# Graph attention on one core: a transposition between two value tiles, and the values product ahead of the transposes

## The chip, the cores and the metric

One core of one Trainium2 chip runs the whole program. The metric is the device time of one execution in microseconds (us). Engines are named TensorE (PE, its weight loads PEld), VectorE (DVE), ScalarE (ACT), GpSimd (POOL) and SyncE (SP).

## The reference, cut to what matters

1250 nodes with 512 features go through four layers of sparse attention and an MLP, and then through two relational graph layers. The edges are turned into a dense 1250 x 1250 table first, so that each attention layer is a dense one with a score bias. For a layer:

```
y = cond_layer_norm(x)
q = (y @ wq + bq) * Dh ** -0.5        # 4 heads of 128
k = y @ wk + bk
v = y @ wv + bv
scores = q . k + bias(edges)          # per head, 1250 x 1250
attn = softmax(scores)
x = x + (attn @ v) @ wo + bo
y = cond_layer_norm(x)
x = x + relu(y @ m_w1 + m_b1) @ m_w2 + m_b2
```

Every product of 32-bit numbers is done as three products of a high and a low part (hi x hi, hi x lo, lo x hi), so nearly each matrix has a `_hi` and a `_lo` tile: ScalarE copies the high part out of PSUM, and VectorE then subtracts it from the same PSUM bank for the low part.

## The kernel before, in words

The 1250 nodes are 10 tiles of T = 125, taken as NP = 5 pairs of W = 250. Each engine has its own program, written out by hand in order; an engine works strictly in that order, and semaphores (`wait`, `then_inc`) join the programs. `a` is the half of a pair, `p` the pair, `lay` the layer.

**Keys, queries, values of a layer** (TensorE from L999, ScalarE from L1413, VectorE from L1905). For each pair TensorE does: modulation products for the next pair (`attention_mods`, L862), four groups of key products (L929, L930, L933), four of query products, the transposition of the next pair's first half (`attention_transposed`, L869), the two value tiles (`value_rows`, L943 to L949, 13 products each), and the transposition of the next pair's second half. ScalarE copies the transposed tile to `yT_hi` (`yT_high`, L1347) and the value tile to `v_hi` (L1413); VectorE makes `yT_lo` (L1795) and `v_lo` (L1887). The next pair's key products wait for `yT_hi` of both halves. The fifth pair's value tiles are done inside the first head.

**The heads.** `i` runs over 20 steps, a head of a pair each, and `a` over the two halves of a pair; `u = 2 * i + a`. The order of each engine in a half step, around the change:
- TensorE (loop of L1080): `scores(i, a)` (L1041, nine products into PSUM banks 0 to 2), `turn(i - 1, a)` (L1055, ten transposes of `prob` into banks 3 to 5), `values(i - 2, a)` (L1069, fifteen products, one half of a head's values product, into bank 6 or 7).
- VectorE (loop of L1994): `masking` (L1963, adds the bias, takes the row maximum, and so frees the score banks), in the second half `q_low` (L1882) for the next head, `pT_low` (L1982, L1985) of the step before, in the last three steps' first half a piece of `wo_low` (L1990), `inverse` (L1974, L1976).
- ScalarE: `pT_high` (L1463, L1465), `exponentials` (L1448), `normalise_rest` (L1454), in the first half `q_high` (L1404), after the second half `head_out` (L1472), the copy of a finished head.
- GpSimd: normalises 1000 of 1254 columns of `prob` (L782) once the inverse is there.

`scores` waits for the masking one half step before, and at the first half of a head for `q_lo` too; `turn` waits for the normalised `prob` and for `pT_lo` of the half step before, which frees its banks; `values` waits for both halves' `pT_lo`. The score banks and the transposition banks exist once each.

Of the kernel before, what the change touches and what calls it, by code (L numbers as in the profile page):

```python
# [7 lines left out]
def gnn_kernel(nc, x_in, src, dst, edge_type, noise,  # L8
# [14 lines left out]
    NP = N // W  # L23
# [30 lines left out]
    with ctx:  # L54
# [77 lines left out]
        yT_hi, yT_lo = [], []  # L132
# [187 lines left out]
        def wait(eng, s, where, i):  # L320
            eng.wait_ge(s.sem, value(s, where, i))
# [150 lines left out]
        def attention_y(p, a):  # L472

            return 2 * (p - 1) + a
# [315 lines left out]
        def _(pe):  # L790
# [90 lines left out]
            def attention_transposed(lay, p, a):  # L881

                if p == 1:
                    if lay:
                        wait(pe, x_done, lay - 1, 2 * NP - 2 + a)
                else:
                    wait(pe, yT_lo_done, lay, attention_y(p, a) - 2)
                transposed(lay, attention_y(p, a), a, yt[p % 2], 2)
# [102 lines left out]
            for lay in range(LAYERS):  # L991
                last = lay + 1 == LAYERS

                def value_rows(p, a):
                    qkv_bank_free(pe, v_lo_done, 2 * p + a, lay)
                    rows(qkv_bank(v_lo_done, 2 * p + a), a, yT_hi[p % 2], yT_lo[p % 2], wv_hi, wv_lo,
                         bv3).then_inc(v_ps.sem, 1)

                for p in range(NP):  # L999
                    s = p % 2  # L1000
                    if p + 1 < NP:
                        attention_mods(lay, p + 1, 0)
                    wait(pe, yT_hi_done, lay, attention_y(p, 1))

                    def lo_ready():
                        wait(pe, yT_lo_done, lay, attention_y(p, 1))

                    if p == 0:
                        wait(pe, w_lo_done, *qkv_weight(lay, "k"))
                    for c in range(4):  # L1010
                        qkv_bank_free(pe, k_lo_done, 4 * p + c, lay)
                        columns(qkv_bank(k_lo_done, 4 * p + c), c, wk_hi, wk_lo, yT_hi[s], yT_lo[s],
                                lo_ready).then_inc(k_ps.sem, 1)
                    if p + 1 < NP:
                        attention_mods(lay, p + 1, 1)
                    if p == 0:
                        wait(pe, w_lo_done, *qkv_weight(lay, "q"))
                    for c in range(4):
                        qkv_bank_free(pe, q_done, 4 * p + c, lay)
                        columns(qkv_bank(q_done, 4 * p + c), c, wq_hi, wq_lo, yT_hi[s], yT_lo[s],  # L1020
                                lo_ready).then_inc(q_ps.sem, 1)
                    if p + 1 < NP:
                        attention_transposed(lay, p + 1, 0)
                    if p == 0:
                        wait(pe, w_lo_done, *qkv_weight(lay, "v"))
                        wait(pe, bv_ready, lay, 0)
                    if p + 1 < NP:
                        for a in range(2):
                            value_rows(p, a)
                        attention_transposed(lay, p + 1, 1)  # L1030

                def scores(i, a):

# [25 lines left out]
                def values(i, half):  # L1059

                    h, s = i % 4, i % 2
                    if half == 0:
                        wait(pe, pT_lo_done, lay, 2 * i + 1)
                        if i >= 2:
                            wait(pe, o_done, lay, i - 2)
                    f = slice(128 * h, 128 * (h + 1))
                    for k in range(5 * half, 5 * half + 5):
                        for x, (v_t, p_t) in enumerate(((v_hi, pT_hi[s]), (v_hi, pT_lo[s]), (v_lo, pT_hi[s]))):
                            g = pe.matmul(PS[:, 6 + s, 0:W], v_t[:, k, f], p_t[:, k, :],  # L1069
                                          start=(k == 0 and x == 0), stop=(k == NT - 1 and x == 2))  # L1070
                    if half:
                        g.then_inc(o_ps.sem, 1)
# [6 lines left out]
                for i in range(4 * NP):  # L1079
                    for a in range(2):  # L1080
                        if i == a == 0:
                            qkv_bank_free(pe, v_lo_done, 2 * (NP - 1), lay)
                            last_value_rows(0, (0, 1), None)
                        scores(i, a)
                        if i == 0 and a == 0:
                            last_value_rows(0, (2, 3), bv3).then_inc(v_ps.sem, 1)
                        elif i == 0:
                            value_rows(NP - 1, a)
                        if i >= 1:
                            turn(i - 1, a)  # L1090
                        if i >= 2:
                            values(i - 2, a)


                def out_proj(p, a):
# [16 lines left out]
                def second_layer(p):  # L1112
# [3 lines left out]
                    for a in range(2):  # L1116
# [2 lines left out]
                             lambda k: wait(pe, h_lo_done, lay, 4 * p + k) if a == 0 and k < 4 else None)\  # L1119
                            .then_inc(w2_ps.sem, 1)  # L1120

                turn(4 * NP - 1, 0)
                values(4 * NP - 2, 0)
                wait(pe, w_lo_done, lay, 3)
# [101 lines left out]
        def _(act):  # L1226
# [169 lines left out]
            for lay in range(LAYERS):  # L1396
# [19 lines left out]
                for p in range(NP):  # L1416
                    cols = slice(W * p, W * (p + 1))
                    if lay == p == 0:
                        act.wait_ge(adj_stored[0], 32 * 4)
                    for c in range(4):  # L1420
                        wait(act, k_ps, lay, 4 * p + c)
                        act.activation(k_hi[:, c, cols], PS[:, qkv_bank(k_lo_done, 4 * p + c), 0:W],
                                       ACT.Identity, bias=cols_all[:, 0, H * lay + c:H * lay + c + 1]).then_inc(k_hi_done.sem, 1)
                    if lay == p == 0:
                        act.wait_ge(sbias_stored[3], 32 * SBIAS_TILES[3])
                    for c in range(4):
                        wait(act, q_ps, lay, 4 * p + c)
                        act.activation(q_raw[:, c, cols], PS[:, qkv_bank(q_done, 4 * p + c), 0:W],
                                       ACT.Identity, bias=cols_all[:, 1, H * lay + c:H * lay + c + 1], scale=SCALE)\
                            .then_inc(q_done.sem, 1)  # L1430
                    if p + 1 == NP:
                        q_high(0)
                        q_high(1)
                    for a in range(2):
                        if p + 1 < NP and a == 0:
                            if p >= 1:
                                wait(act, v_ps, lay, 2 * p - 1)
                            yT_high(lay, attention_y(p + 1, 0), 0, yT_hi[(p + 1) % 2], 2)
                        if p + 1 < NP:
                            value_high(p, a)  # L1440
                    if p + 1 < NP:
                        yT_high(lay, attention_y(p + 1, 1), 1, yT_hi[(p + 1) % 2], 2)


                def exponentials(i, a):
# [38 lines left out]
                for i in range(4 * NP):  # L1484
                    for a in range(2):
                        if i >= 1:
                            pT_high(i - 1, a)
                        if i == 0:
                            value_high(NP - 1, a)
                        exponentials(i, a)  # L1490
                        normalise_rest(i, a)
                        if a == 0 and 2 <= i + 1 < 4 * NP:
                            q_high(i + 1)
                    if i >= 2:
                        head_out(i - 2)
                    if i >= 4 * NP - 4:
                        k = i - (4 * NP - 4)
                        if k == 0:
                            wait(act, w_in[0], *(("setup", 1) if lay == 0 else (lay - 1, 1)))
                            wait(act, masked, lay, 8 * NP - 9)  # L1500
                        act.activation(wo_hi[:, k, :], wo_raw[:, k, :], ACT.Copy).then_inc(w_hi_done.sem, 1)


                o_high(0)
                pT_high(4 * NP - 1, 0)
                o_high(1)
                pT_high(4 * NP - 1, 1)
# [83 lines left out]
        def _(v):  # L1591
# [284 lines left out]
            for lay in range(LAYERS):  # L1876
# [27 lines left out]
                for p in range(NP):  # L1904
# [34 lines left out]
                        q_low(1)  # L1939
                    if 1 <= p < NP - 1:  # L1940
                        wait(v, v_ps, lay, 2 * p - 1)
                    if p + 1 < NP:
                        attention_yT_low(p + 1, 0)
                    for a in range(2):
                        if lay and (p, a) in ((0, 1), (1, 1), (2, 1)):
                            wait(v, x_stored[p + 2], lay, -1)
                        if p + 1 < NP:
                            value_low(p, a)
                    if p + 1 < NP:
                        attention_yT_low(p + 1, 1)  # L1950


                def masking(i, a):
# [245 lines left out]
```

## Time and profile before

| | |
|---|---|
| median of 3 runs | 2277.64 us (2276.08 to 2279.65) |
| profiled execution, first to last instruction | 2277.0 us (its time beyond this span is not given) |
| TensorE busy | 2186.6 us, 96% |
| VectorE busy | 1553.6 us, 68% |
| ScalarE busy | 1111.7 us, 49% |
| GpSimd busy | 533.6 us, 23% |
| mean granted TensorE clock | 0.992 |

Busy times overlap. A TensorE product is pipelined: its length in the profile is longer than the distance to the start of the next one, so start times tell more than lengths. In a timeline row the columns are start, length, engine, line, operation, output and inputs, shapes and count; in brackets stands the idle time of that engine before it, and what ended it.

### The profile page before, as it was taken

Reading aid. Unit: us, or ns where it says so; the run is one execution under the profiler, and the core shown is the slowest. Engines: PE = TensorE matmul, PEld = TensorE weight load, DVE = VectorE, ACT = ScalarE, POOL = GpSimd, SP = SyncE. Lnnn points to the kernel's source line nnn. Section 1 sums busy time; section 2 is a strip of 40 time slices with the busy share of each in tenths; the row PEclk is TensorE's granted clock in tenths of the full one; section 3 lists DMA queues with packets and bytes.
Section 4 is the critical chain, followed back from the end, with each engine's and each line's share of the span. In section 5 each row is a group of like instructions: output and inputs, shape, how many; then the busy total and the mean of one; then the engine's idle time right before and its main releaser. Section 6 shows DMA issues by size and latency. Waiting matters only on the chain.

```text
span 2277.0 us, 36720 instructions
## 1 busy us (share of the span) xinstructions
PE 2186.6 (96%) x13912; PEld 1907.4 (84%) x13912; DVE 1553.6 (68%) x3347; ACT 1111.7 (49%) x1808; POOL 533.6 (23%) x399
## 2 busy tenths in 40 slices
PE   4999989999999999999999999999999999999998
PEld 1665678899988899988989998898999887877887
DVE  9999995577875467787547787753778773253243
ACT  6166653577633367753336775233777343231321
POOL 4000000366400046630005662000666100000000
PEclk9899999999999999999999999999999999999999
DMA  8997871210230020031111103111110431162034
GB/s 252 306 274 241 253 255 49 64 34 23 72 95 29 20 67 24 23 111 62 33 32 46 45 1 111 65 29 34 43 46 2 137 84 21 21 113 34 1 73 107
DMA packets 137379, 189.59 MB, mean 83 GB/s; under 512 B 61285, under 2 KB 61733, under 8 KB 137211
## 3 DMA queue, kind: packets, MB, share of 16 engines
q1 hardware_dynamic: 133208, 180.48, 28.7%
q10 hardware_dynamic: 4003, 6.79, 0.9%
q8 instruction: 114, 1.87, 0.4%
q14 instruction: 54, 0.44, 0.1%
HBM read 155.16 MB, written 32.07 MB: 82 GB/s over the span
## 4 chain that ended last, share of the span: by engine, by line
PE 83%; DVE 11%; ACT 3%; issue 2%; DVEq 1%; POOL 0%; ACTq 0%; POOLq 0%
PE PS L1069 12%; PE PS L1041 12%; PE PS L1055 7%; PE PS L943 7%; PE PS L945 6%; PE PS L944 6%; PE PS L929 5%; PE PS L933 5%; PE PS L930 5%; PE PS L1207 4%; PE PS L1217 4%; PE PS L850 3%; PE PS L801 2%; PE PS L862 1%; PE PS L949 1%
## 5 line engine op out<-in xcount | busy, mean ns | idle before, releaser
L782 POOL TENSOR_SCALAR prob<-prob,inv_den 125x1000 f32<-125x1000 f32 x160 | 444.3, 2777 | 0.0
L1963 DVE CUSTOM_DVE_ANT_0 prob<-PS,sbias 125x1254 f32<-125x1254 f32 x160 | 233.6, 1460 | 57.3 <-issue 57.3
L770 POOL TENSOR_TENSOR rstd<-var_eps,neg_half 125x2 f32<-125x2 f32 x45 | 34.7, 770 | 949.8 <-DVE var_eps L1611 949.8
L1982 DVE TENSOR_TENSOR pT_lo<-PS,pT_hi 125x1000 fp32r<-125x1000 f32 x160 | 192.0, 1200 | 83.1 <-ACT pT_hi L1465 82.1
L1069 PE MATMUL PS<-pT_hi,v_hi 125*128 125x250 f32 x800 | 236.5, 296 | 0.0
L1069 PE MATMUL PS<-pT_lo,v_hi 125*128 125x250 f32 x800 | 224.4, 280 | 0.0
L1069 PE MATMUL PS<-pT_hi,v_lo 125*128 125x250 f32 x800 | 223.0, 279 | 0.0
L1448 ACT ACTIVATE prob<-prob,neg_max 125x1254 f32<-125x1254 f32 x160 | 215.3, 1346 | 0.0
L1463 ACT ACTIVATE pT_hi<-PS 125x1000 fp32r<-125x1000 f32 x160 | 161.9, 1012 | 100.0 <-PE PS L1055 98.8
L1055 PEld LDWEIGHTS PS<-ident,prob 125*125 125x125 f32 x1600 | 198.5, 189 | 11.3 <-POOL prob L782 5.7
L1055 PE MATMUL PS<-ident,prob 125*125 125x125 f32 x1600 | 201.4, 273 | 6.2 <-DVE pT_lo L1985 5.7
L1069 PEld LDWEIGHTS PS<-pT_lo,v_hi 125*128 125x128 f32 x800 | 152.2, 190 | 0.2
L1069 PEld LDWEIGHTS PS<-pT_hi,v_hi 125*128 125x128 f32 x800 | 151.9, 190 | 0.2
L1069 PEld LDWEIGHTS PS<-pT_hi,v_lo 125*128 125x128 f32 x800 | 151.5, 189 | 0.0
L850 PEld LDWEIGHTS PS<-src_hot,dst_hot 128*125 128x125 bf16 x588 | 100.4, 196 | 59.2 <-DVE src_hot L1729 53.7
L1341 ACT ACTIVATE count_add<-PS 125x1254 int16<-125x1254 f32 x98 | 118.4, 1215 | 62.3 <-PE PS L850 57.3
L850 PE MATMUL PS<-src_hot,dst_hot 128*125 128x418 bf16 x588 | 129.5, 358 | 3.2 <-DVE src_hot L1729 3.0
L1525 ACT ACTIVATE hT_lo_raw<-PS,cols_all 128x250 f32<-128x250 f32 x80 | 37.6, 470 | 192.3 <-PE PS L933 192.3
L1041 PE MATMUL PS<-k_hi,q_hi 128*125 128x418 f32 x480 | 119.6, 357 | 7.8 <-DVE row_max L1963 4.1
L1454 ACT ACTIVATE prob<-prob,inv_den 125x250 f32<-125x250 f32 x160 | 80.7, 505 | 92.7 <-DVE inv_den L1976 92.7
L781 POOL TENSOR_TENSOR pool_slot<-pool_slot 1x1 f32<-1x1 f32 x160 | 29.3, 183 | 391.8 <-DVE inv_den L1976 391.8
L1041 PE MATMUL PS<-k_lo,q_hi 128*125 128x418 f32 x480 | 117.9, 354 | 0.0
(337 smaller groups left out, 5577.0 us busy)
## 6 DMA issues: line engine op xcount, KB each, us to landing
basis_t<-in_L_gnn_basis_dram SPq DMA_DIRECT2D x320, 192.0 KB, 4.5
sbias<-score_bias SPq DMA_DIRECT2D x40, 548.6 KB
adj<-adj SPq DMA_DIRECT2D x20, 546.9 KB
w_lo_raw<-in_L_gnn_m_w_dram SPq DMA_DIRECT2D x8, 1024.0 KB, 6.4
score_bias<-biases SPq DMA_DIRECT2D x10, 548.6 KB
adj<-count SPq DMA_DIRECT2D x10, 546.9 KB
xc<-x_lat SPq DMA_DIRECT2D x12, 448.0 KB
x_first<-x_lat SPq DMA_DIRECT2D x10, 448.0 KB
```

What stands on the lines that cost most here:

```text
L782: pool.tensor_scalar(prob[u % 3][:, 0:SPLIT], prob[u % 3][:, 0:SPLIT], inv_den[0:T, u % 4:u % 4 + 1], None, ALU.mult)\
L850: g = pe.matmul(PS[0:T, 3 * b + j, 0:SB], dst_hot[n // 2 % 2][:, 0:T, 2 * b + h], src_hot[b][:, h, SB * j:SB * (j + 1)], start=(h == 0), s ...
L943: pe.matmul(o, x_hi[:, k, n], w_hi[:, k, :], start=(k == 0), stop=False)
L944: pe.matmul(o, x_hi[:, k, n], w_lo[:, k, :], start=False, stop=False)
L945: g = pe.matmul(o, x_lo[:, k, n], w_hi[:, k, :], start=False, stop=(row3 is None and k == 3))
L1041: g = pe.matmul(PS[0:T, j, 0:SB], q_t[:, h, n], k_t[:, h, SB * j:SB * (j + 1)], start=(x == 0), stop=(x == 2))
L1055: g = pe.transpose(PS[0:T, 3 + k // 4, T * (k % 4):T * (k % 4 + 1)], prob[u % 3][:, T * k:T * (k + 1)], ident[0:T, 0:T])
L1069: g = pe.matmul(PS[:, 6 + s, 0:W], v_t[:, k, f], p_t[:, k, :], start=(k == 0 and x == 0), stop=(k == NT - 1 and x == 2))
L1448: act.activation(prob[u % 3][:], prob[u % 3][:], ACT.Exp, bias=neg_max[0:T, u % 4:u % 4 + 1], accum_out=den[0:T, u % 4:u % 4 + 1]).then_in ...
L1463: act.activation(pT_hi[i % 2][:, 0:8, n].rearrange("p (b c) t -> p b c t", b=2), PS[0:T, 3:5, 0:4 * T].rearrange("p b (c t) -> p b c t", c ...
L1963: v.tensor_tensor_reduce(prob[u % 3][:].rearrange("p (j s) -> p j s", j=3), PS[0:T, 0:3, 0:SB], sbias[p % 2][a][:].rearrange("p (j s) -> p ...
L1982: v.tensor_tensor(pT_lo[i % 2][:, 0:8, n].rearrange("p (b c) t -> p b c t", b=2), PS[0:T, 3:5, 0:4 * T].rearrange("p b (c t) -> p b c t", ...
```

## The change

On TensorE the second transposition of the next pair moves between the two value tiles, and the copies and subtractions of ScalarE and VectorE follow the new order. In the loop over heads, `values` moves half a head later and stands ahead of `turn`; the last piece runs behind the loop. `head_out` moves into the first half of the following step.

```diff
                     if p + 1 < NP:
-                        for a in range(2):
-                            value_rows(p, a)
+                        value_rows(p, 0)
                         attention_transposed(lay, p + 1, 1)
+                        value_rows(p, 1)
...
+                        if a == 0 and i >= 3:
+                            values(i - 3, 1)
+                        if a == 1 and i >= 2:
+                            values(i - 2, 0)
                         if i >= 1:
                             turn(i - 1, a)
-                        if i >= 2:
-                            values(i - 2, a)
...
+                values(4 * NP - 3, 1)
                 turn(4 * NP - 1, 0)
                 values(4 * NP - 2, 0)
...
-                    for a in range(2):
-                        if p + 1 < NP and a == 0:
-                            if p >= 1:
-                                wait(act, v_ps, lay, 2 * p - 1)
-                            yT_high(lay, attention_y(p + 1, 0), 0, yT_hi[(p + 1) % 2], 2)
-                        if p + 1 < NP:
+                    if p + 1 < NP:
+                        if p >= 1:
+                            wait(act, v_ps, lay, 2 * p - 1)
+                        for a in range(2):
+                            yT_high(lay, attention_y(p + 1, a), a, yT_hi[(p + 1) % 2], 2)
                             value_high(p, a)
-                    if p + 1 < NP:
-                        yT_high(lay, attention_y(p + 1, 1), 1, yT_hi[(p + 1) % 2], 2)
...
                         if a == 0 and 2 <= i + 1 < 4 * NP:
                             q_high(i + 1)
-                    if i >= 2:
-                        head_out(i - 2)
+                        if a == 0 and i >= 3:
+                            head_out(i - 3)
...
                 o_high(0)
+                head_out(4 * NP - 3)
                 pT_high(4 * NP - 1, 0)
...
-                    if p + 1 < NP:
-                        attention_yT_low(p + 1, 0)
                     for a in range(2):
+                        if p + 1 < NP:
+                            attention_yT_low(p + 1, a)
                         if lay and (p, a) in ((0, 1), (1, 1), (2, 1)):
                             wait(v, x_stored[p + 2], lay, -1)
                         if p + 1 < NP:
                             value_low(p, a)
-                    if p + 1 < NP:
-                        attention_yT_low(p + 1, 1)
```

## Rows read from the trace of the kernel before

**Rows 1.** The page: engines' busy time with share and instructions, and GpSimd's costliest group.

```profile
PE 2186.6 (96%) x13912; PEld 1907.4 (84%) x13912; DVE 1553.6 (68%) x3347; ACT 1111.7 (49%) x1808; POOL 533.6 (23%) x399
...
L782 POOL TENSOR_SCALAR prob<-prob,inv_den 125x1000 f32<-125x1000 f32 x160 | 444.3, 2777 | 0.0
```

**Rows 2.** Stretches, the first layer's heads: stretch, length, busy per engine, clock, DMA.

```profile
420.00:621.00 201.00, 196.47 (x1407) 189.86 (x1406) 155.42 (x400) 144.27 (x251) 118.41 (x81) 1.00 0.13 39
```

**Rows 3.** TensorE's waits over the span: us in total, times, longest.

```profile
PE PS L929 <- ACT yT_hi L1347: 6.2, 16, 0.7
...
PE PS L1041 <- DVE row_max L1963: 4.1, 5, 1.1
PE PS L1041 <- DVE q_lo L1882: 3.5, 4, 0.9
```

**Rows 4.** Timeline of two pair boundaries in the second layer, several engines.

```profile
755.50 0.39 PE L949 MATMUL PS<-bv,ones_r 128*125 128x512 f32 x1
755.74 0.59 PE L869 MATMUL PS<-ident,yt 125*128 125x125 f32 x4
755.93 0.60 ACT L1413 ACTIVATE v_hi<-PS 125x512 fp32r<-125x512 f32 x1 [2.44 <-PE PS L949]
...
756.40 0.40 PE L862 MATMUL PS<-bias_mod,cond 96*125 96x512 f32 x1
756.43 0.58 ACT L1347 ACTIVATE yT_hi<-PS 128x500 fp32r<-128x500 f32 x1
...
757.06 0.38 PE L929 MATMUL PS<-yT_hi,wk_hi 128*128 128x250 f32 x1 [0.27 <-ACT yT_hi L1347]
...
794.93 0.59 PE L869 MATMUL PS<-ident,yt 125*128 125x125 f32 x4
...
796.26 0.38 PE L929 MATMUL PS<-yT_hi,wk_hi 128*128 128x250 f32 x1 [0.74 <-ACT yT_hi L1347]
```

**Rows 5.** Timeline of one steady head of the first layer, several engines.

```profile
502.99 0.74 PE L1041 MATMUL PS<-k_hi,q_hi 128*125 128x418 f32 x3
...
504.72 1.25 PE L1055 MATMUL PS<-ident,prob 125*125 125x125 f32 x10
...
505.73 0.37 PE L1069 MATMUL PS<-pT_hi,v_hi 125*128 125x250 f32 x1
...
506.01 1.01 ACT L1463 ACTIVATE pT_hi<-PS 125x1000 fp32r<-125x1000 f32 x1 [0.68 <-PE PS L1055]
...
507.32 1.20 DVE L1982 TENSOR_TENSOR pT_lo<-PS,pT_hi 125x1000 fp32r<-125x1000 f32 x1 [0.67 <-ACT pT_hi L1465]
...
507.59 0.74 PE L1041 MATMUL PS<-k_hi,q_hi 128*125 128x418 f32 x3
...
508.95 0.16 DVE L1976 TENSOR_TENSOR inv_den<-inv_den,has_edge 125x1 f32<-125x1 f32 x1
...
509.51 1.46 DVE L1963 CUSTOM_DVE_ANT_0 prob<-PS,sbias 125x1254 f32<-125x1254 f32 x1 [0.40 <-issue]
...
511.14 0.41 DVE L1882 TENSOR_TENSOR q_lo<-q_raw,q_hi 128x250 fp32r<-128x250 f32 x1
...
512.15 0.35 PE L1041 MATMUL PS<-k_hi,q_hi 128*125 128x418 f32 x1
```

**Rows 6.** Timeline of the second and third head of the first layer.

```profile
436.31 1.32 PE L1055 MATMUL PS<-ident,prob 125*125 125x125 f32 x10 [0.50 <-DVE pT_lo L1985]
...
437.81 0.08 DVE L1963 DVE_READ_ACCUMULATOR2_ANT row_max<- 125x1 f32 x1
...
438.05 0.41 DVE L1882 TENSOR_TENSOR q_lo<-q_raw,q_hi 128x250 fp32r<-128x250 f32 x1
438.52 0.84 PE L1041 MATMUL PS<-k_hi,q_hi 128*125 128x418 f32 x3 [0.89 <-DVE q_lo L1882]
...
440.61 0.16 DVE L1976 TENSOR_TENSOR inv_den<-inv_den,has_edge 125x1 f32<-125x1 f32 x1
...
440.76 1.47 DVE L1963 CUSTOM_DVE_ANT_0 prob<-PS,sbias 125x1254 f32<-125x1254 f32 x1
```

**Rows 7.** Timeline of the end of the first layer's heads.

```profile
600.22 0.68 DVE L1990 TENSOR_TENSOR wo_lo<-wo_lo_raw,wo_hi 128x512 fp32r<-128x512 f32 x1
...
605.03 1.32 PE L1055 MATMUL PS<-ident,prob 125*125 125x125 f32 x10 [1.26 <-DVE pT_lo L1985]
```

## The prediction

> **What bounds the kernel now.** I read the page first: TensorE is busy 2186.6 of 2277.0 us [rows 1], so nearly every microsecond by which TensorE waits longer or less shows in the time. Then the stretches: one layer's attention heads take 201 us, 196.47 of them with TensorE busy, at the full granted clock (1.00, the 2.4 GHz level) [rows 2]. There are four such layers. Then the waits of TensorE: in the layers they are few. The products of the next pair's keys wait for `yT_hi` 6.2 us in all, the scores wait 4.1 us for the masking's `row_max` and 3.5 us for `q_lo` [rows 3]. So the change has little to win, and the question is what its new order makes late. For that I read the timeline of one pair boundary [rows 4], of one head in steady state [rows 5] and of the first heads of a layer, where the queues still wait for each other [rows 6].
>
> The profiled execution has a span of 2277.0 us, and its time beyond that is not given; it stands 0.6 us under the median of the timed runs, 2277.64. I put the sum on the median.
>
> **Part 1: the value tiles and the transposition.** Today the second half's transposition stands behind both value tiles. ScalarE then copies a value tile (755.93, 0.60) and only after it `yT_hi` (756.43, 0.58); the key product that needs it starts at 757.06, though the modulation products ahead of it would have let it start at 756.40 + 0.24 = 756.64 (such products start 0.24 apart: 755.50, 755.74): 0.42 us lost [rows 4]. The first pair of a layer follows other work and has no such loss; pairs 2 to 4 do, 12 times: 5.0 us. Pair 5 has no modulation products as cover: its key product starts 796.26 - 794.93 = 1.33 us behind the transposes, which take 0.59 to their end, 0.16 of it usually overlapped (0.40 long, 0.24 apart): 0.90 lost [rows 4], 4 times, 3.6 us. With the transposition a value tile earlier (13 products of 0.24 us, 3.1 us), ScalarE has `yT_hi` ready behind it before the second value tile ends. The value evacuations change places with the transposed tiles on ScalarE and VectorE, but none is needed before the third group of key products of the next pair. Gain: 5.0 + 3.6 = 8.6 us; bounds 5 (if one of the two kinds stays) and 8.6, since it can't give more than what is waited; the list of waits has 6.2 of it as idle time [rows 3].
>
> **Part 2: the values product ahead of the transposes.** The work is the same, with no DMA in it and nothing moved past the queues of SP or GpSimd. TensorE's order in half a head goes from scores, transposes, values to scores, values, transposes. So each transposition starts later behind its scores by one values half: 507.59 - 505.73 = 1.86 us [rows 5]. VectorE's order is not changed: masking, (in the second half of a head) `q_lo`, `pT_lo`, inverse, then the next masking. Here lies the cost: VectorE waits for the later `pT_hi` with the next masking queued behind it, and TensorE's next scores wait for that masking.
>
> The slack of today: masking waits 0.40 us for the scores after the inverse is done (509.51, idle 0.40), and `q_lo` ends at 511.55 where the next head's scores start at 512.15; less the 0.06 that a start takes (438.46 to 438.52) that is 0.54. Together 0.94 us [rows 5, 6]. The shift is 1.86, so 0.92 us a head cannot be hidden.
>
> The same as a loop, from one transposition to that of the same half a head later:
> - scores to transposes in the new order: 1.73 for the scores (504.72 - 502.99) and 1.86 for the values, 3.59. The values' first product is longer today because it follows transposes; in the new order the scores' first one pays that instead, so I leave the sum as it is [rows 5]
> - transposes to `pT_hi` 1.29 (506.01 - 504.72), to `pT_lo` 1.31, to the end of the inverse 1.79 (507.32 to 509.11) [rows 5]
> - the masking starts as the inverse ends (440.76 against 440.77) and takes 1.47; from the end of its accumulator read (437.89) to the end of `q_lo` (438.46) and the scores (438.52) it is 0.63 [rows 6]
>
> Sum: 3.59 + 1.29 + 1.31 + 1.79 - 0.01 + 1.47 + 0.63 = 10.07 us, where a head now takes 512.15 - 502.99 = 9.16 [rows 5]. Low end 9.98 (the longer first product, some 0.09, hidden in the wait), high end 10.17 (0.10 more for scores that have waited: three products take 0.84 at 438.52 and 0.74 at 502.99) [rows 5, 6]. I take 10.07, +0.91 a head, because both ways of working it out meet there. The other half's link is shorter, since its scores need no `q_lo`; once the first half is late, its scores come with slack. The loop binds from the fourth head to the nineteenth, 16 a layer, 64 in all: 64 x 0.91 = 58.2 us.
>
> Added to it, by layer:
> - In the eighteenth and nineteenth head a piece of `wo_lo` stands between `pT_lo` and the inverse, 0.68 us [rows 7]: inside the slack today, then in the loop. 2 x 0.68 = 1.4; between 0 and that, and I take all of it, as VectorE works in order.
> - The edges: one values half leaves the third head and is done behind the loop. That adds 1.8 at the end. At the start it gives back less than its 1.86, for the scores that follow then wait for a masking that ends only at 442.23, and the next for `q_lo` [rows 6]. Net between 0 and 1.9; I take the middle, 0.9.
> - Behind the loop the wait of the last transposes for `pT_lo` (1.26) [rows 7] stays: before as after, one values half lies between them. ScalarE's copy of a head comes behind `oT_hi` there rather than ahead of it: a small gain at most, once a layer, taken as zero.
>
> Four layers: 4 x 2.3 = 9.2 us.
>
> Costed at nothing: ScalarE's copy of a finished head, half a head earlier beside `q_hi`, hidden by the wait for the next transposes (if that is gone, `pT_hi` is late by a few tenths: the last rival). GpSimd's normalising (2.78 us) [rows 1] starts as late as the inverse, but the transposition that reads it is a whole head behind and ends up later by as much. `values` finds its `pT_lo` ready half a head longer than now.
>
> Sum: 58.2 + 9.2 - 8.6 = +58.8 us: 2277.64 + 58.8 = 2336.4. With the ends (64 x 0.09 = 5.8 to either side; `wo_lo` and edges -9.2 and +4; part 1 less by up to 3.6) the forecast's own range is 2321 to 2350.
>
> **The rivals.**
> - *Only the odd link counts* (0.07): if `q_lo` does not stand in the loop, the scores need the masking alone; bounded below by nothing behind its end in place of 0.63, and above by that; I take the 0.06 of a start, 9.50 a head. 64 x 0.34 + 9.2 - 8.6 = +22: 2300. The `q_lo` wait at 438.52 (0.89 us) [rows 6] speaks against it.
> - *Faster* (0.05): the slack covers the whole shift and only part 1 is left: 2277.64 - 8.6 = 2269.0. It happens if the loop closes within 9.16 us, that is if VectorE reaches the next masking 0.91 us sooner than the rows have it. For it: over the page VectorE is busy only 68% [rows 1] and could run sooner. Against: its order ties the masking to the late `pT_lo`, and at 440.76 masking starts within 0.01 us of the inverse's end [rows 6].
> - *The clock falls* (0.03): the stretch with the first heads' waits of 0.50 and 0.89 us runs at 1.00 throughout [rows 2, 6], so waits of this size alone did not lower it. If one head in ten ran at the 1.2 GHz level, TensorE's 9.16 us would double there: 6.4 x 9.16 = 59 us more, 2395. The Trainium skill ("TensorE: Matmul & The Clock Gate", section "A second HAM failure mode: psum-queue depth-cycling") tells of a kernel whose short, frequent pauses between groups of products made the clock swing; by that rule this rival would come true, and the trace of before does not agree.
> - A further 0.05 for a wait that I do not see (ScalarE late for `pT_hi`, say: each 0.1 us in the loop is 6.4 us), slower still, 2350 to 2390.
>
> **How the numbers follow.** The forecast has 0.80, within it about 0.76 inside its own range. To hold 8 in 10 the range reaches down to the `q_lo` rival: 2300 to 2350. A measurement here can tell about 0.2%, 4.6 us. Slower: the forecast, the first, third and last rival, 0.94 (0.80 + 0.07 + 0.03 + 0.05, less 0.01 for cases that meet the bound); same 0.02, faster 0.04 (of the rival's 0.05, with 0.01 for a part 1 that gives little).
>
> **What the changed profile would show.** Key products no longer wait for `yT_hi`. In a steady head: scores of the first half waiting about 0.9 us for `q_lo`, some 64 times; masking starting at the inverse's end with no idle time in the first half; a head of 10.1 us; VectorE's idle time ahead of `pT_lo`. Granted clock 1.00. I am wrong if heads stay at 9.16, if the wait is named for anything but `q_lo` or `row_max`, or if transposes wait for `normed`.

## The result, and the profile after

The changed kernel takes 2333.07 us (median of 4 runs, 2331.58 to 2334.89) against 2278.64 (4 runs, 2276.08 to 2281.28): ratio 1.0245, 95% interval 1.023 to 1.0259, 54.4 us slower. The span of the profiled execution is 2329.8 us against 2277.0.

The page of the changed kernel, engines' busy time, the chain that ended last by engine, and the group of VectorE's maskings:

```profile
PE 2192.3 (94%) x13912; PEld 1903.2 (82%) x13912; DVE 1554.3 (67%) x3347; ACT 1111.4 (48%) x1808; POOL 533.6 (23%) x399
...
PE 69%; DVE 21%; ACT 6%; issue 3%; DMA 1%; DVEq 1%; SPq 0%; POOL 0%; ACTq 0%
...
L1962 DVE CUSTOM_DVE_ANT_0 prob<-PS,sbias 125x1254 f32<-125x1254 f32 x160 | 234.3, 1464 | 8.0 <-issue 7.7
```

The same two lines of the kernel before:

```profile
PE 83%; DVE 11%; ACT 3%; issue 2%; DVEq 1%; POOL 0%; ACTq 0%; POOLq 0%
...
L1963 DVE CUSTOM_DVE_ANT_0 prob<-PS,sbias 125x1254 f32<-125x1254 f32 x160 | 233.6, 1460 | 57.3 <-issue 57.3
```

The busy times have hardly moved from [rows 1]: the same instructions take the same time. What moved is the chain: 21% of it now runs through VectorE (11% before). VectorE sat idle 57.3 us in all ahead of the maskings before, and 8.0 now. The page names no releaser there ("issue"); in the timeline of before the idle time ends as the scores do (the last three products of the scores run from 508.73 to 509.46, masking starts at 509.51). So VectorE no longer waits for TensorE's scores; TensorE waits for VectorE.

TensorE's waits in the changed kernel (us in total, times, longest):

```profile
PE PS L1041 <- DVE q_lo L1883: 51.4, 68, 1.3
...
PE PS L1041 <- DVE row_max L1962: 5.7, 9, 1.1
PE PS L1055 <- DVE pT_lo L1984: 5.6, 5, 1.3
```

Against [rows 3]: the key products' wait for `yT_hi` (6.2 us, 16 times) is gone from the list, and the scores' wait for `q_lo` has grown from 3.5 us, 4 times, to 51.4 us, 68 times: the 64 heads of the prediction and the 4 that were there.

One steady head of the changed kernel, from the timeline, to be laid beside [rows 5]:

```profile
503.01 1.47 DVE L1962 CUSTOM_DVE_ANT_0 prob<-PS,sbias 125x1254 f32<-125x1254 f32 x1
...
504.65 0.41 DVE L1883 TENSOR_TENSOR q_lo<-q_raw,q_hi 128x250 fp32r<-128x250 f32 x1
505.11 0.84 PE L1041 MATMUL PS<-k_hi,q_hi 128*125 128x418 f32 x3 [0.72 <-DVE q_lo L1883]
...
508.68 1.25 PE L1055 MATMUL PS<-ident,prob 125*125 125x125 f32 x10
...
509.69 0.82 PE L1041 MATMUL PS<-k_hi,q_hi 128*125 128x418 f32 x3
509.97 1.01 ACT L1463 ACTIVATE pT_hi<-PS 125x1000 fp32r<-125x1000 f32 x1 [1.91 <-PE PS L1055]
...
511.28 1.20 DVE L1981 TENSOR_TENSOR pT_lo<-PS,pT_hi 125x1000 fp32r<-125x1000 f32 x1 [2.04 <-ACT pT_hi L1465]
...
512.91 0.16 DVE L1975 TENSOR_TENSOR inv_den<-inv_den,has_edge 125x1 f32<-125x1 f32 x1
...
513.06 1.47 DVE L1962 CUSTOM_DVE_ANT_0 prob<-PS,sbias 125x1254 f32<-125x1254 f32 x1
...
513.25 1.25 PE L1055 MATMUL PS<-ident,prob 125*125 125x125 f32 x10
...
515.16 0.84 PE L1041 MATMUL PS<-k_hi,q_hi 128*125 128x418 f32 x3 [0.66 <-DVE q_lo L1883]
```

Every link can be read off. Scores at 505.11, transposes at 508.68: 3.57. `pT_hi` 1.29 later, `pT_lo` 1.31 on, the inverse's end at 513.07, and masking at 513.06 at once; 2.10 behind it the next head's scores, at 515.16. The first rows show this last link in detail: masking 503.01, `q_lo` done at 505.06, scores at 505.11. The wait in brackets is 0.66 to 0.72 where the prediction had about 0.9, because the bracket counts from the modelled end of the transposes: from start to start the scores follow the transposes by 1.91 (513.25 to 515.16), and by 1.01 where nothing is waited for (508.68 to 509.69), which is 0.90 more. VectorE stands idle for 2.04 us ahead of `pT_lo` while TensorE later waits for VectorE: the two wait for each other in turn. Two later starts of a head give its length:

```profile
525.23 0.84 PE L1041 MATMUL PS<-k_hi,q_hi 128*125 128x418 f32 x3 [0.68 <-DVE q_lo L1883]
...
535.29 0.84 PE L1041 MATMUL PS<-k_hi,q_hi 128*125 128x418 f32 x3 [0.66 <-DVE q_lo L1883]
```

10.06 us, where it was 9.16.

The pair boundary, to be laid beside [rows 4]:

```profile
747.51 0.59 PE L869 MATMUL PS<-ident,yt 125*128 125x125 f32 x4
747.71 0.60 ACT L1416 ACTIVATE v_hi<-PS 125x512 fp32r<-125x512 f32 x1 [2.43 <-PE PS L949]
748.21 0.59 ACT L1350 ACTIVATE yT_hi<-PS 128x500 fp32r<-128x500 f32 x1
...
751.21 0.40 PE L862 MATMUL PS<-bias_mod,cond 96*125 96x512 f32 x1
...
751.45 0.28 PE L929 MATMUL PS<-yT_hi,wk_hi 128*128 128x250 f32 x1
```

The copy of the value tile still stands ahead of `yT_hi`, but `yT_hi` is there at 748.80, while the second value tile runs; the key product follows its neighbour by 0.24 and waits for nothing.

Where the 54.4 us come from, by start times in the two traces, per layer: the heads from the fourth to the start of the twentieth take 162.26 us (444.72 to 606.98) in place of 146.32 (448.12 to 594.44), +15.9; the third head 8.69 in place of 9.60, -0.9; from the twentieth head's first scores to its last-but-two transposition 8.14 in place of 6.32, +1.8; from the first key product of the next layer to its first scores 88.6 in place of 91.2, -2.5. Sum +14.3, times four 57.3. The last stretch of the program, the relational layers, which the change does not touch, took 400.7 us in this profile and 405.4 in that of before; with it the sum comes to 52.6, and the two spans differ by 52.8. What of the 2.9 us between 57.3 and the 54.4 of the medians belongs where, single profiles can't tell.

### The profile page after: what moved, and what is told of

It reads as the page before. It is cut to its first block, busy times and chain, and to the rows that moved or that the text cites. A ratio compares the mean times of both kernels' runs of the same rounds, so it can differ in the third digit from the quotient of the medians.

```text
span 2329.8 us, 36720 instructions
## 1 busy us (share of the span) xinstructions
PE 2192.3 (94%) x13912; PEld 1903.2 (82%) x13912; DVE 1554.3 (67%) x3347; ACT 1111.4 (48%) x1808; POOL 533.6 (23%) x399
## 4 chain that ended last, share of the span: by engine, by line
PE 69%; DVE 21%; ACT 6%; issue 3%; DMA 1%; DVEq 1%; SPq 0%; POOL 0%; ACTq 0%
PE PS L1041 7%; PE PS L1069 7%; PE PS L943 6%; PE PS L945 6%; PE PS L944 6%; PE PS L933 4%; PE PS L929 4%; PE PS L930 4%; DVE prob L1962 4%; PE PS L1055 4%; PE PS L1210 4%; PE PS L1220 4%; DVE pT_lo L1981 4%; PE PS L850 4%; ACT pT_hi L1463 3%
## 5 line engine op out<-in xcount | busy, mean ns | idle before, releaser
L1069 PE MATMUL PS<-pT_hi,v_hi 125*128 125x250 f32 x800 | 224.3, 280 | 0.0
L1055 PEld LDWEIGHTS PS<-ident,prob 125*125 125x125 f32 x1600 | 188.1, 188 | 10.0 <-POOL prob L782 5.7
L1041 PE MATMUL PS<-k_hi,q_hi 128*125 128x418 f32 x480 | 131.9, 383 | 57.3 <-DVE q_lo L1883 51.4
L1041 PEld LDWEIGHTS PS<-k_hi,q_hi 128*125 128x125 f32 x480 | 77.3, 186 | 76.9 <-DVE q_lo L1883 66.5
```

Of the source, the lines that this page charges most:

```text
L1041: g = pe.matmul(PS[0:T, j, 0:SB], q_t[:, h, n], k_t[:, h, SB * j:SB * (j + 1)], start=(x == 0), stop=(x == 2))
L1055: g = pe.transpose(PS[0:T, 3 + k // 4, T * (k % 4):T * (k % 4 + 1)], prob[u % 3][:, T * k:T * (k + 1)], ident[0:T, 0:T])
```

## The experiments

Each was run beside the kernel before; the ratio is to that.

**1. The first part alone.**

```diff
-                        for a in range(2):
-                            value_rows(p, a)
+                        value_rows(p, 0)
                         attention_transposed(lay, p + 1, 1)
+                        value_rows(p, 1)
```

(and the matching order of copies; the heads as before)

> The kernel before with the first part of the change alone (second transposition between the two value tiles, copies in the same order); the heads as before. If the two parts act independently, as I hold: 2.5 us less a layer, as the two traces show between the end of the MLP and the first scores (39.13 and 52.05 us before, 38.17 and 50.5 after), so 10 us less, about 2268.6, ratio 0.9956, and no wait of key products for yT_hi. Rival: the gain in the key and value stage was only shifted, and comes back as a longer start of the heads; then within 3 us of 2278.6.

2266.34 us (5 runs), ratio 0.9946 (0.9933 to 0.996), 11.8 us less. The stretch from the next layer's first key product to its first scores is 88.6 us as in the change, the heads are those of before (146.32), and no wait for `yT_hi` is left. The gain is real, stands by itself, and is not given back. This kernel is faster than both.

**2. The second part alone.** The change's loop over heads, its end and `head_out`, with the key and value stage of before.

> The kernel before with the second part alone (values half a head on and ahead of the transposes). By the loop over VectorE: +16.8 us a layer as the two traces have it (15.9 in the heads from the fourth on, 0.9 at the edges), +67 in all, 2346, ratio 1.0295; steady heads 10.06 us; TensorE waiting for q_lo about 51 us in all. Rival, that the parts act on each other (the later value copies delay the first head's scores): less than 2340 or more than 2352.

2344.65 us (4 runs), ratio 1.0293 (1.0277 to 1.0309), 66.5 us more. Its waits of TensorE:

```profile
PE PS L1041 <- DVE q_lo L1886: 51.5, 68, 1.3
...
PE PS L929 <- ACT yT_hi L1350: 6.2, 16, 0.7
```

Both are there side by side, the new wait and the old one. -11.8 and +66.5 make +54.7, the whole change 54.4: within the intervals, some 3 us to either side of each part, the parts don't act on each other.

**3. Take one link out of the loop.** The changed kernel with the next head's queries split half a head sooner.

```diff
-                        if a == 0 and 2 <= i + 1 < 4 * NP:
-                            q_high(i + 1)
+                        if a == 1 and i + 2 < 4 * NP:
+                            q_high(i + 2)
...
-                        if a == 1 and 2 <= i + 1 < 4 * NP:
+                        if a == 0 and 2 <= i + 1 < 4 * NP:
                             q_low(i + 1)
```

> The changed kernel with the split of the next head's queries moved half a head ahead on ScalarE and VectorE, so that q_lo no longer stands between the second half's masking and the next scores. If q_lo is a link of the loop: the scores then need the masking alone, 0.48 us sooner (0.63 less 0.15), heads of 9.59 us in place of 10.06, 64 x 0.47 = 30 us less, 2303; waits move from q_lo to row_max and now stand in both halves. If q_lo is only the last of several things that end together (rival), heads stay at 10.0 and the time at 2333. If VectorE is simply short of time: no gain either.

2299.61 us (4 runs), ratio 1.0092 (1.0077 to 1.0108): 33 us less than the change. Starts of three successive scores products, the first and the third of the same half of a head:

```profile
520.59 0.81 PE L1041 MATMUL PS<-k_hi,q_hi 128*125 128x418 f32 x3
...
525.50 0.81 PE L1041 MATMUL PS<-k_hi,q_hi 128*125 128x418 f32 x3
...
530.13 0.81 PE L1041 MATMUL PS<-k_hi,q_hi 128*125 128x418 f32 x3
```

9.54 us a head in place of 10.06, and the list of waits has `row_max` in place of `q_lo`:

```profile
PE PS L1041 <- DVE row_max L1962: 19.2, 58, 1.1
```

So `q_lo` was a link worth 0.5 us, and the masking ahead of it is now what the scores wait for. In steady heads that wait is named at the second half's scores alone, not in both halves as I expected. The kernel is still slower than before: the loop is shorter, and still a loop over VectorE.

**4. The same link in the order of before** (the first part with the earlier split).

> The first part alone together with the earlier split of the queries. In the order of before the q_lo link has 0.54 us of slack in steady heads, so only the 0.89 us wait at the start of a layer's heads can shrink, by about 0.48 us a layer: 2 us less than the first part alone, about 2266.7, steady heads unchanged at 9.15. If the link cost something in every head there, 30 us less.

2265.70 us (5 runs), ratio 0.9947 (0.9934 to 0.9961): the same as the first part alone. Steady heads stay at 146.32 for 16, as expected, so the link costs nothing there. The 2 us at the start of the heads did not come: the scores' wait for `q_lo` is gone, but the transposes' for `pT_lo` grew from 5.8 us, 7 times, to 8.8, 12 times, and the scores' for `row_max` from 4.1 us, 5 times, to 5.7, 9 times.

```profile
PE PS L1055 <- DVE pT_lo L1980: 8.8, 12, 1.3
PE PS L1041 <- DVE row_max L1958: 5.7, 9, 1.1
```

**5. A dose in the loop of the change.** One more VectorE operation in the second half of 17 steps a layer; its result is not read.

```diff
+                        if a == 1 and 2 <= i + 1 < 4 * NP - 1:
+                            for _ in range(1):
+                                wait(v, q_hi_done, lay, i + 1)
+                                h1, p1 = (i + 1) % 4, (i + 1) // 4
+                                v.tensor_tensor(q_lo[:, (i + 2) % 4, :], q_raw[:, h1, W * p1:W * (p1 + 1)],
+                                                q_hi[:, h1, :].bitcast(fp32), ALU.subtract)
                         if a == 1 and 2 <= i + 1 < 4 * NP:
                             q_low(i + 1)
```

> The changed kernel with one more VectorE subtraction of the size of q_lo (0.41 us, some 0.34 start to start) ahead of q_lo in the second half of 17 steps a layer; its result is written to a slot that is free and is not read. If those heads are bound by the loop over VectorE, each of 16 a layer takes all of it: 64 x 0.34 = 22 us more, 2355, heads of 10.40. If VectorE had free time there (it is busy 67%), nothing: 2333.

2356.34 us (4 runs), ratio 1.0355 (1.034 to 1.0371): 23 us more than the change. By the starts in the trace the dose shows with 0.34 in 16 of the 17 steps of a layer, 64 times in all, 21.8 us; one dose vanishes in the third head (8.68 us, 8.69 in the change). Two starts of a head:

```profile
505.67 0.84 PE L1041 MATMUL PS<-k_hi,q_hi 128*125 128x418 f32 x3 [1.05 <-DVE q_lo L1883]
...
516.07 0.83 PE L1041 MATMUL PS<-k_hi,q_hi 128*125 128x418 f32 x3 [1.00 <-DVE q_lo L1883]
```

10.40 a head, 0.34 more. VectorE is busy 67% of the span, and a third of a microsecond given to it in the steady loop shows in full.

**6. The same dose in the kernel before.** The edit of experiment 5.

> The kernel before with the same extra subtraction at the same place. The prediction read 0.54 us of slack there, more than 0.34: steady heads stay at 9.15 and only the start of each layer's heads, which waits for q_lo already, grows by 0.34: 1.4 us more, about 2280. Rival: the order of before is as tight as the new one and the dose shows in full, 22 us more.

2277.08 us (11 runs), ratio 1.0006 (0.9997 to 1.0015): no difference. The two subtractions and the scores behind them:

```profile
510.56 0.41 DVE L2000 TENSOR_TENSOR q_lo<-q_raw,q_hi 128x250 fp32r<-128x250 f32 x1
510.89 0.41 DVE L1882 TENSOR_TENSOR q_lo<-q_raw,q_hi 128x250 fp32r<-128x250 f32 x1
...
511.58 0.74 PE L1041 MATMUL PS<-k_hi,q_hi 128*125 128x418 f32 x3
```

`q_lo` ends at 511.30, 0.28 ahead of the scores, 0.22 more than a start takes: of the slack of 0.54 the dose took 0.32 and the rest is left. The 1.4 us expected at the start of the heads were taken back in the third head (9.27 in place of 9.60 us, behind a start of 17.60 in place of 17.27).

**7. Half a head on, but behind the transposes.** The changed kernel with `turn` ahead of `values` in the loop.

```diff
+                        if i >= 1:
+                            turn(i - 1, a)
                         if a == 0 and i >= 3:
                             values(i - 3, 1)
                         if a == 1 and i >= 2:
                             values(i - 2, 0)
-                        if i >= 1:
-                            turn(i - 1, a)
```

> The changed kernel with the values product half a head on as in the change, but behind the transposes as before. This parts the two moves. If the place ahead of the transposes is the whole cost and the half head costs nothing: back near the first part alone, 2270. But ScalarE's pT_hi of a head's first half writes a buffer that the same step's values product has to finish reading first, and that product would now stand behind the transposes: pT_hi then starts about 3.07 us behind the first transpose in place of 1.29, +1.78, while scores to transposes give back 1.86. By that loop, 9.99 a head: about 2328 to 2333, so hardly better than the change.

2375.45 us (4 runs), ratio 1.0432 (1.0416 to 1.0448): worse than the change, and worse than I expected. The wait is where I looked for it, but the loop that binds is another:

```profile
502.30 1.25 PE L1055 MATMUL PS<-ident,prob 125*125 125x125 f32 x10
...
505.41 1.01 ACT L1463 ACTIVATE pT_hi<-PS 125x1000 fp32r<-125x1000 f32 x1 [2.76 <-PE PS L1069]
...
506.72 1.20 DVE L1981 TENSOR_TENSOR pT_lo<-PS,pT_hi 125x1000 fp32r<-125x1000 f32 x1 [2.50 <-ACT pT_hi L1465]
...
508.39 1.32 PE L1055 MATMUL PS<-ident,prob 125*125 125x125 f32 x10 [1.36 <-DVE pT_lo L1984]
```

`pT_hi` starts 3.11 us behind the first transpose (expected 3.07), held by the values product. But then `pT_lo` frees the transposition banks late, and the other half's transposes wait 1.36 for them: 6.09 from one half's transposes to the next, and 10.70 a head (508.39 to the next such start at 519.09). The other 4.61 of it is TensorE's own work without a wait. I had closed the loop over the masking and left out the one over the banks.

**8. Only the copies in the new order**, TensorE's order as before.

> The kernel before with only the copies of the key and value stage in a new order (ScalarE and VectorE take the transposed tile ahead of the second value tile), TensorE's order as before. If the place of the transposition on TensorE is what gains: key products start hardly sooner, by the 0.06 us between the end of the transposes and the start of the copy today, 1 us in all at most, and the waits for yT_hi stay at 5 to 6 us. If the order of the copies alone gains: the wait is gone and the time is 10 us less.

2277.38 us (one run, so no interval). The wait for `yT_hi` is 5.2 us, 16 times (6.2 before), and the key and value stage about 0.2 us a layer shorter. It is the place of the transposition on TensorE, with the copies in the matching order, that gains.

**9. Ahead of the transposes, but not half a head on**, on top of the first part. (`head_out` and the last piece behind the loop are as before.)

```diff
+                        if i >= 2:
+                            values(i - 2, a)
                         if i >= 1:
                             turn(i - 1, a)
-                        if i >= 2:
-                            values(i - 2, a)
```

> The first part of the change with the values product ahead of the transposes but not half a head on (each half in the step in which it was before). It shows what the half head is for. The first half of a head's product needs pT_lo of the transposition just before it: 4.13 us behind that transposition's start and 0.15 to start, where TensorE comes to it after 2.74. So from the second half's transposes to the next first half's 4.28 + 1.86 = 6.14 us, and on to the second half's 1.01 + 1.73 + 1.86 = 4.60: heads of 10.74, waits named for pT_lo at the values product, 64 x 1.59 = 102 us more than the first part alone, about 2368. Rival: the place ahead of the transposes costs the same 0.92 a head whenever the product runs, then 2266 + 59 = 2325.

2376.76 us (4 runs), ratio 1.0444 (1.0427 to 1.0462): 110 us more than the first part alone. A head takes 10.62 us (500.95 to 511.57), near the 10.74 expected, but the waits are named elsewhere:

```profile
500.95 0.84 PE L1041 MATMUL PS<-k_hi,q_hi 128*125 128x418 f32 x3 [0.66 <-DVE q_lo L1879]
503.21 0.39 PE L1069 MATMUL PS<-pT_hi,v_hi 125*128 125x250 f32 x1 [0.27 <-DVE pT_lo L1980]
...
505.06 1.25 PE L1055 MATMUL PS<-ident,prob 125*125 125x125 f32 x10
...
509.61 1.25 PE L1055 MATMUL PS<-ident,prob 125*125 125x125 f32 x10
...
511.57 0.84 PE L1041 MATMUL PS<-k_hi,q_hi 128*125 128x418 f32 x3 [0.71 <-DVE q_lo L1879]
...
513.79 0.39 PE L1069 MATMUL PS<-pT_hi,v_hi 125*128 125x250 f32 x1 [0.23 <-DVE pT_lo L1980]
```

The scores wait some 0.7 for `q_lo` as in the change, and the values product waits only 0.2 to 0.3 more for `pT_lo`, not 1.59. The loop that binds is nevertheless the expected one: from the second half's transposes (509.61) to the values product that `pT_lo` releases (513.79) 4.18, from a values product to its transposes (503.21 to 505.06) 1.85, and on to the second half's transposes (505.06 to 509.61) 4.55, together 10.58. The loop of the change needs only 10.06. So the scores' wait for `q_lo` takes up time that TensorE would else spend waiting for `pT_lo` just behind; no run tests this by itself. The name of a wait tells what came last at that place, not which loop binds. The rest of the 110 us lies in part at the ends of the heads, where transposes wait up to 3.0 for `pT_lo` in place of 1.3. Read with experiment 7: the half head saves the values product its wait for `pT_lo`, the place ahead of the transposes saves `pT_hi` its wait for the values product; one without the other is worse than both, and both together still lose to the order of before.

## Why the prediction came out as it did

The direction, the mechanism and nearly the size were right: 2336.4 forecast, 2333.07 measured. By its own steps:

- *Part 1, 8.6 us:* mis-sized. The traces show 2.5 us a layer, 10.1 us in all, and by itself it measured 11.8 (interval 9 to 15). I counted the time until the key product started; its first product after the wait was also longer, 0.38 [rows 4] in place of the 0.28 at 751.45 above, and that goes too: 16 times 0.10. That the gain can't be more than the wait was wrong by this.
- *The loop, 10.07 a head:* 10.06 measured. Experiments 3 (one link out, 0.5 us), 5 (dose, all of it shows) and 6 (the same dose in the slack of before, nothing) show that it is this loop and not VectorE's load. The prediction worked it out twice, as shift less slack and as a sum around the loop; the expectation of experiment 7 had one loop alone, and another one bound.
- *`wo_lo`, 2 x 0.68:* the two heads with it are longer by 0.60 each (6.07 in place of 5.47 for their second half); neighbours on VectorE overlap by some 0.08, and I had left that in. 0.6 us too much over four layers; it is made good by heads that took 9.145 on average before (146.32 for 16) in place of my 9.16.
- *The edges, +0.9 a layer:* -0.91 and +1.82, net 0.91. I had taken the middle of a range from 0 to 1.9; that it fell just there is luck.
- *Behind the loop, zero:* the last transposes' wait is there unchanged (4.27 us from transposes to transposes in both kernels), and the time from the last transposes to the MLP is 23.7 in both.
- *The copy of a finished head, zero:* no run moves it by itself, but the trace of the change has room for it: it runs from 503.73 to 504.09, and ScalarE then sits idle 0.33 until the transposes release `pT_hi` at 504.42.
- *The rival without `q_lo`* was priced at 9.50 a head, with a 0.06 start behind the masking; experiment 3 has 9.54. It was the right price for a kernel that this one is not.
- *The rival that ends faster* is what experiment 1 does, at 2266.34 rather than 2269.0: it took leaving part 2 out.
- *The clock* stayed at 1.00 in the heads with their 64 waits of some 0.7 us. The row is the first layer's heads; from 330 to 1929 us, which holds all four layers, the mean is 1.00 too:

```profile
420.00:636.00 216.00, 199.19 (x1402) 189.65 (x1402) 155.62 (x398) 143.48 (x248) 118.55 (x81) 1.00 0.12 37
```

The Trainium skill ("TensorE: Matmul & The Clock Gate", section "A second HAM failure mode: psum-queue depth-cycling") tells of a kernel whose short, frequent pauses between groups of products make the clock swing between its two levels. The row above shows no such swing in this kernel: pauses of 0.7 us, one in 10 us, left it at the full level.

The forecast put the change at +58.8 us; it measured +54.4. Without part 1 the forecast has 58.2 + 9.2 = 67.4 us, and the traces have 4 times 16.85, the same. Part 1 gains 1.5 more than the 8.6 forecast. The other 2.9 is what lies between the traces' sum and the medians, and stays open.

## What to carry to other kernels

Where engines in strict order hand a single set of banks around, follow the loop: start at one instruction, add up the links until the same instruction comes again, and compare with the time that the busiest engine needs for that piece; an engine that is busy two thirds of the time can still be the one that binds. Moving 1.86 us of work ahead of a step is free only as far as the slack behind that step goes, and the slack can be read as idle time ahead of the next instructions in the chain. Try the parts of a change one at a time: here one part gained 11.8 us and the other lost 66.5, and the sum hid both.

## What the runs showed of the hardware that was not expected

The relational layers at the end, the same in all kernels, took 405.4 us in the profile of before and 400.7 in that of the changed kernel. The difference is TensorE's clock. The stretch with its granted clock, in the kernel before (and a piece of it) and in the changed one:

```profile
1871.60:2277.00 405.40, 396.22 (x1812) 320.15 (x1810) 154.64 (x249) 107.49 (x130) 1.39 (x2) 0.98 0.28 53
1880.00:1890.00 10.00, 9.45 (x32) 7.66 (x33) 6.30 (x17) 1.19 (x3) 0.69 (x1) 0.66 0.17 53
```

```profile
1929.00:2329.80 400.80, 391.68 (x1813) 316.08 (x1811) 154.59 (x249) 107.58 (x130) 1.39 (x2) 1.00 0.29 54
```

In the kernel before the clock fell to the 1.2 GHz level twice in that stretch: near 1881 us for about 7 us, and near 2079 us for about 3.5 us. Meanwhile products of 512 columns started 0.43 us apart in place of 0.23. Both times a wait stood just ahead (1.45 and 1.83 us), and behind it a row of very small products (4 columns each). The two falls cost 3.1 and 1.6 us, which is the whole difference of 4.7. In the changed kernel the same waits and the same products ran at the full level, so they alone do not bring the clock down; what decides is open. Over the eleven profiles the stretch takes between 400.7 and 405.4 us; that of experiment 3, with 402.3, lies between, with one short fall. So the price of these falls, up to 4.7 us in a single profile, is 0.2% of the time: as much as a small change.
